# Attention with rounded weights: results of two steps rounded together, probabilities turned a step later

## The reference, cut to what the change touches

Four layers of attention and feed-forward run in one launch. The change lies in layer 2's attention: 16 heads on the input itself and 16 on a second sequence, with weights and inputs rounded to fp8. The joined results are clipped and rounded to fp8 before the last projection.

## Time and profile before

| what | value |
|---|---|
| time, median of 3 runs (lowest to highest) | 1773.34 us (1770.59 to 1778.77) |
| the profiled execution, and its span | 1777.32 us, 1775.5 us |
| busy in the span: PE, DVE, ACT, POOL | 87%, 73%, 48%, 34% |
| this stage: first and last matmul of scores | 543.1 us, 966.3 us |
| first and last matmul of the last projection | 573.5 us, 978.5 us |
| one filler matmul (128x512 bf16, line 47) | 379 ns |
| POOL idle before the normalising of L2848, from 640 us on | 58.8 us |

### The profile page before, as it was taken

The page is one execution under the profiler, slowest core; times in us unless marked ns, Lnnn a source line. Parts: engine busy times, 40 slices in busy tenths (PEclk is TensorE's granted clock), DMA queues, the critical chain, the costliest instruction groups (busy, mean ns, idle before and its releaser), DMA issues. The chain is left out here.

```text
span 1775.5 us, 29487 instructions
## 1 busy us (share of the span) xinstructions
PE 1538.3 (87%) x9280; PEld 1132.8 (64%) x9322; DVE 1301.0 (73%) x3620; ACT 854.9 (48%) x2491; POOL 608.7 (34%) x734
## 2 busy tenths in 40 slices
PE   4999899895578888888888999999888999899994
PEld 3454344463246667666776687888775776788883
DVE  6779697798878899898988347576555444478877
ACT  3255485573546677667776132333331222345452
POOL 1100000675647778887875310111013001221000
PEclk9899999997689999999999999999999999899997
DMA  4356200200929100000000600000046332532200
GB/s 166 101 150 208 82 0 1 90 1 7 240 81 364 40 1 2 1 1 1 1 1 1 210 17 14 17 13 19 7 163 173 100 108 78 206 104 98 78 28 13
DMA packets 103401, 132.50 MB, mean 75 GB/s; under 512 B 13968, under 2 KB 88945, under 8 KB 99281
## 3 DMA queue, kind: packets, MB, share of 16 engines
q1 hardware_dynamic: 87488, 106.23, 18.7%
q0 software_dynamic: 8992, 18.23, 4.0%
q10 hardware_dynamic: 6768, 6.16, 1.0%
HBM read 85.75 MB, written 46.94 MB: 75 GB/s over the span
## 5 line engine op out<-in xcount | busy, mean ns | idle before, releaser
L309 POOL TENSOR_TENSOR g_next_rstd<-g_next_ve,g_minus_half 128x1 f32<-128x1 f32 (+3 forms) x14 | 10.7, 762 | 380.7 <-DVE g_next_ve L299 364.1
L2520 PE MATMUL l2fa_psQ<-l2fa_xT,l2f_home 128*128 128x128 f32 x1024 | 121.5, 277 | 0.0
L2520 PEld LDWEIGHTS l2fa_psQ<-l2fa_xT,l2f_home 128*128 128x128 f32 x1024 | 118.3, 194 | 2.4 <-DMA l2f_home<-in_L2f_kvT 1.1
L3026 ACT ACTIVATE l2x_probs<-l2x_psS,l2x_nmax 128x128 f32<-128x128 f32 x256 | 91.0, 375 | 13.7 <-DVE l2x_nmax L2945 13.6
L3319 POOL TENSOR_TENSOR route_rrms<-route_vrms,g_minus_half 128x1 f32<-128x1 f32 x8 | 5.7, 706 | 253.4 <-DVE route_vrms L3341 253.4
L2857 POOL TENSOR_TENSOR l2x_vsm<-l2x_vraw,l2x_smooth_row 128x512 f32<-128x512 f32 x64 | 91.7, 1432 | 0.0
L2848 POOL TENSOR_TENSOR l2x_probs<-l2x_probs,l2x_rtotal 128x512 f32<-128x512 f32 x64 | 66.6, 1041 | 70.3 <-DVE l2x_rtotal L2951 70.3
L3901 POOL DMA_INDIRECT routed_rows<-rows,route_slot_of x32 | 31.8, 995 | 148.7 <-DMA rows<-moe_yg 136.9
L1649 ACT ACTIVATE l2fa_probs<-l2fa_psS,l2fa_bias 128x128 f32<-128x128 f32 x128 | 45.3, 366 | 76.3 <-DVE l2fa_bias L1633 76.3
L3168 PEld LDWEIGHTS l2x_psS<-l2x_kT,l2x_qT 128*128 128x128 f32 x512 | 66.5, 193 | 22.9 <-issue 21.6
L1097 POOL TENSOR_TENSOR l1a_probs<-l1a_probs,l1a_rtotal 128x512 f32<-128x512 f32 x64 | 65.3, 1042 | 26.9 <-DVE l1a_rtotal L1135 26.9
(11 more groups left out here) (569 smaller groups left out, 4602.8 us busy)
## 6 DMA issues: line engine op xcount, KB each, us to landing
rows<-g_row SPq DMA_DIRECT2D x1, 18304.0 KB, 60.5
kT_ctx<-l0f_late SPq DMA_DIRECT2D x32, 256.0 KB, 2.4
v_ctx<-l0f_late SPq DMA_DIRECT2D x32, 256.0 KB, 2.4
l3a_kT<-kT_ctx SPq DMA_DIRECT2D x8, 1024.0 KB, 4.9
l3a_v<-v_ctx SPq DMA_DIRECT2D x8, 1024.0 KB, 4.8
l0f_wrow<-in_L_ffn_w SPq DMA_DIRECT2D x12, 512.0 KB, 4.5
moe_xg<-rows SPq DMA_DIRECT2D x47, 128.0 KB, 2.0
rows<-moe_yg ACTq DMA_DIRECT2D x47, 128.0 KB, 1.7
```

Of the source, the lines that this page charges most:

```text
L2520: last = nc.tensor.matmul(psQ[bank][:, j, :], w[:, c, h * HD:(h + 1) * HD], xT[u][:, c, :], start=(c == 0), stop=(c == KC - 1))
L3026: last = nc.scalar.activation(probs[:, n % 2, j, :], psS[:, j, :], ACT.Exp, bias=nmax[:, n % 2, j:j + 1], scale=1.0, accum_out=total[:, n ...
```

```diff
--- before.py
+++ after.py
@@ -2754,16 +2754,15 @@
         kve, qve, qbias = T.sb("kve", [P, 4]), T.sb("qve", [P, 4]), T.sb("qbias", [P, 4])
         krstd, qrstd = T.sb("krstd", [P, 2, 4]), T.sb("qrstd", [P, 2, 4])
         kn, qn = T.sb("kn", [P, 2, 4, HD]), T.sb("qn", [P, 2, 4, HD])
-        qT = T.sb("qT", [P, 4, 4, P])
+        qT = T.sb("qT", [P, 3, 4, P])
         kT = T.sb("kT", [P, 2, 4, P])
         vraw = T.sb("vraw", [P, 2, 4, HD])
         vsm = T.sb("vsm", [P, 3, 8, HD])
         nmax, total, rtotal = T.sb("nmax", [P, 2, 4]), T.sb("total", [P, 2, 4]), T.sb("rtotal", [P, 2, 4])
         probs = T.sb("probs", [P, 2, 4, P])
         pT = T.sb("pT", [P, 2, 4, P])
-        cc = T.sb("cc", [P, 2, 4, P], BF16)
-        cl, cm, cr = T.sb("cl", [P, 4, P], BF16), T.sb("cm", [P, 4, P], BF16), T.sb("cr", [P, 4, P], BF16)
-        catT = T.sb("catT", [P, 2, 4, P], BF16)
+        cc = T.sb("cc", [P, 3, 8, P], BF16)
+        cm = T.sb("cm", [P, 8, P], BF16)
         psP = [T.ps(f"psP{u}", [P, 4, P]) for u in range(3)]
         psN = T.ps("psN", [P, 4, P])
         psX = psN[:, :, :].bitcast(BF16).rearrange("p j t -> p (j t)").rearrange("p (k t) -> p k t", t=P)
@@ -2795,7 +2794,7 @@
 
         def steps(one):
 
-            for t in range(N + LAG + 4):
+            for t in range(N + LAG + 7):
                 one(t, t - LAG)
 
         with nc.Block() as block:
@@ -2862,10 +2861,10 @@
 
                 def one(t, n):
                     b, i = divmod(t, NQ)
+                    if 1 <= t <= N:
+                        query_rstd(t - 1)
                     if 0 <= n < N:
                         normalise(n)
-                    if 1 <= t <= N:
-                        query_rstd(t - 1)
                     if keys_at(t):
                         key_rstd(t)
                     if t < N and t % 2:
@@ -2950,18 +2949,18 @@
                     wait(dve, normed, n - 1)
                     nc.vector.reciprocal(rtotal[:, n % 2, :], total[:, n % 2, :]).then_inc(inverted, 1)
 
-                def clip_values(n):
-                    dve.wait_ge(cc_ready, n + 1)
-                    o.step(nc.vector.tensor_scalar(cl[:, :, :], cc[:, n % 2, :, :], FP8_MAX, -FP8_MAX, ALU.min, ALU.max))
-                    o.step(nc.vector.tensor_scalar(cm[:, :, :].bitcast(U16), cl[:, :, :].bitcast(U16), EXPONENT16, None,
+                def clip_pair(j):
+                    dve.wait_ge(cc_ready, 2 * j + 2)
+                    pair = cc[:, j % 3, :, :]
+                    o.step(nc.vector.tensor_scalar(pair, pair, FP8_MAX, -FP8_MAX, ALU.min, ALU.max))
+                    o.step(nc.vector.tensor_scalar(cm[:, :, :].bitcast(U16), pair.bitcast(U16), EXPONENT16, None,
                                                    ALU.bitwise_and))
 
-                def round_values(n):
+                def round_pair(j):
+                    pair = cc[:, j % 3, :, :]
                     o.step(nc.vector.tensor_scalar(cm[:, :, :], cm[:, :, :], FP8_LEAST, GRID16, ALU.max, ALU.mult))
-                    o.step(nc.vector.tensor_tensor(cr[:, :, :], cl[:, :, :], cm[:, :, :], ALU.add))
-                    wait(dve, y_done, n - 1)
-                    nc.vector.tensor_tensor(catT[:, n % 2, :, :], cr[:, :, :], cm[:, :, :], ALU.subtract)\
-                        .then_inc(cat_ready, 1)
+                    o.step(nc.vector.tensor_tensor(pair, pair, cm[:, :, :], ALU.add))
+                    nc.vector.tensor_tensor(pair, pair, cm[:, :, :], ALU.subtract).then_inc(cat_ready, 1)
 
                 def add(b):
                     dve.wait_ge(y_done, NQ * (b + 1))
@@ -2970,8 +2969,8 @@
 
                 def one(t, n):
                     b, i = divmod(t, NQ)
-                    if n >= 4 and (n - 4) % NQ == NQ - 1:
-                        add((n - 4) // NQ)
+                    if n >= 7 and (n - 7) % NQ == NQ - 1:
+                        add((n - 7) // NQ)
                     if 1 <= t <= N:
                         query_variance(t - 1)
                     if 0 <= n < N:
@@ -2980,9 +2979,11 @@
                         key_norm(t - 1)
                     if keys_at(t):
                         key_variance(t)
-                    if 0 <= n - 2 < N:
-                        clip_values(n - 2)
-                        round_values(n - 2)
+                    if 0 <= n - 4 < N + 1:
+                        if n % 2 == 0 and n - 4 < N:
+                            clip_pair((n - 4) // 2)
+                        elif n % 2:
+                            round_pair((n - 5) // 2)
                     if 0 <= n + 1 < N:
                         maxima(n + 1)
                     if 1 <= t <= N and not on_act(t - 1):
@@ -3001,7 +3002,7 @@
                         elif i == 4:
                             apply_scales(b + 1)
                     if 0 <= t - N < len(NEXT_PAIRS):
-                        dve.wait_ge(added, B - 1)
+                        dve.wait_ge(added, NEXT_PAIRS[t - N].stop)
                         L.variance(dve, o, G.x, NEXT_PAIRS[t - N], L.var_ready["l2fa"], rms_eps=1e-6)
 
                 dve.wait_ge(W.consts_made, W.CONSTS)
@@ -3039,8 +3040,8 @@
                 def copy_queries(t):
                     norm = 2 if cross(t) else 0
                     act.wait_ge(q_turned, t + 1)
-                    wait(act, s_ready, t - 3)
-                    nc.scalar.activation(qT[:, t % 4, :, :], psN[:, :, :], ACT.Identity,
+                    wait(act, s_ready, t - 2)
+                    nc.scalar.activation(qT[:, t % 3, :, :], psN[:, :, :], ACT.Identity,
                                          bias=W.head_bs[:, norm:norm + 1], scale=W.head_ws[:, norm:norm + 1])\
                         .then_inc(q_copied, 1)
 
@@ -3070,8 +3071,8 @@
 
                 def copy_output(n):
                     act.wait_ge(o_ready, n + 1)
-                    wait(act, cat_ready, n - 1)
-                    nc.scalar.copy(cc[:, n % 2, :, :], psO[:, :, :]).then_inc(cc_ready, 1)
+                    wait(act, y_done, n - 5)
+                    nc.scalar.copy(cc[:, n // 2 % 3, 4 * (n % 2):4 * (n % 2) + 4, :], psO[:, :, :]).then_inc(cc_ready, 1)
 
                 def one(t, n):
                     b, i = divmod(t, NQ)
@@ -3080,11 +3081,11 @@
                     if 2 <= t < N + 2:
                         copy_queries(t - 2)
                     if 0 <= n - 1 < N:
-                        copy_output(n - 1)
+                        copy_turned(n - 1)
+                    if 0 <= n - 2 < N:
+                        copy_output(n - 2)
                     if t < N and t % 2:
                         copy_values(t)
-                    if 0 <= n < N:
-                        copy_turned(n)
                     if 1 <= t <= N and on_act(t - 1):
                         query_norm(t - 1)
                     if keys_at(t - 1):
@@ -3165,7 +3166,7 @@
                     pe.wait_ge(k_copied, n // 2 + 1)
                     wait(pe, probs_ready, n)
                     for j in range(4):
-                        last = nc.tensor.matmul(psS[:, j, :], qT[:, n % 4, j, :], kT[:, n // 2 % 2, 2 * (n % 2) + j // 2, :],
+                        last = nc.tensor.matmul(psS[:, j, :], qT[:, n % 3, j, :], kT[:, n // 2 % 2, 2 * (n % 2) + j // 2, :],
                                                 start=True, stop=True)
                     last.then_inc(s_ready, 1)
 
@@ -3187,16 +3188,22 @@
 
                 def output(n):
                     b, i = divmod(n, NQ)
-                    pe.wait_ge(cat_ready, n + 1)
+                    if n % 2 == 0:
+                        pe.wait_ge(cat_ready, n // 2 + 1)
                     if i == 0:
                         wait(pe, added, b)
                     for j in range(4):
-                        last = nc.tensor.matmul(psY[:, :], catT[:, n % 2, j, :], W.wproj[:, 4 * i + j, :],
+                        last = nc.tensor.matmul(psY[:, :], cc[:, n // 2 % 3, 4 * (n % 2) + j, :], W.wproj[:, 4 * i + j, :],
                                                 start=(i == 0 and j == 0), stop=(i == NQ - 1 and j == 3))
                     last.then_inc(y_done, 1)
 
                 def one(t, n):
                     b, i = divmod(t, NQ)
+                    if n == N:
+                        pe.wait_ge(v_copied, N // 2)
+                        keep_busy(nc, G, psP[0][:, :, :], 8)
+                    if 0 <= n - 1 < N:
+                        turn(n - 1)
                     if t == 2:
                         keep_busy(nc, G, psT[:, :, :], 9)
                     if 2 <= t < N + 2:
@@ -3205,11 +3212,6 @@
                         keys_or_values(t)
                     if 0 <= n + 1 < N:
                         scores(n + 1)
-                    if n == N - 1:
-                        pe.wait_ge(v_copied, N // 2)
-                        keep_busy(nc, G, psP[0][:, :, :], 8)
-                    if 0 <= n < N:
-                        turn(n)
                     if t == 1:
                         keep_busy(nc, G, psT[:, :, :], 7)
```

(8 more changed lines are left out.)

## The result

The changed kernel takes 1799.72 us (1797.02 to 1802.27, four runs) against 1772.72 us before: ratio 1.0138, 95% interval 1.0117 to 1.0159. It is slower by 27 us, where 24 us of gain were forecast.

What follows compares the result with a forecast made beforehand. The prediction took VectorE, nearest to full in the attention, to set the step: 29 us saved less 5 us of drain, about 24 us, from 1773.3 to 1750 us, range 1735 to 1768 us.

Steps and rivals of the forecast that it cites:

- A pair of steps is rounded in about 2.8 us, so 29 us are saved.: VectorE's rounding in the attention: 2.8 us per two steps instead of 3.70, saving 29 us over 32 pairs.
- GpSimd doing the query deviations first only shortens a wait and makes room.: In the attention, query deviations before the normalising shorten TensorE's 29.1 us idle before turning the queries, making room for VectorE's saving.
- That order adds little gain of its own, as the gain is VectorE's.: GpSimd's new order in the attention adds little itself, since TensorE has only one to two tenths free.
- Turning the probabilities a step later removes TensorE's wait for them.: In the attention, TensorE's 8.7 us idle before turning the probabilities goes almost wholly.
- The longer drain costs about 4.5 us.: End of the attention stage: three more draining steps, each with four fillers of 0.379 us, add about 4.5 us.
- The strongest way to the other side: the rounding falls on steps already crowded, nothing is saved, and the drain leaves 1782 us.: Attention: 1.8 us of rounding joins VectorE's key and query normalising; no saving, longer drain, 1782 us; chance of slower 0.09.

## Why the prediction was wrong

The main cause is that VectorE's rounding now runs at the same time as GpSimd's wide multiplications, and the two hold each other up: the one that starts second takes longer. In the changed kernel 42 of the 64 rounding additions, of 1,024 elements each, started behind a GpSimd instruction over 512 elements, and all 42 took over 1 us; the 16 that met none took 0.69 us. With GpSimd's two multiplications cut to one column and their time filled with narrow powers, in the unchanged order, the changed kernel took 1755.6 us in place of 1799.7 us. The kernel before, treated alike, took 1775.1 us, about as untreated (1772.7 us). By these runs the meetings of the two engines cost 44 us, and without them the change would have gained 18 to 20 us.

- *A pair of steps is rounded in about 2.8 us, so 29 us are saved.* This term failed. Its prices, 0.41 us for a scalar operation and 0.69 us for an addition, came from rows in which GpSimd was at a narrow power. Undisturbed they hold: with the wide work cut and its time filled in, the five instructions sum to 84.1 us, against 32 pairs at the forecast 2.61 us, 83.5 us. In the changed kernel they sum to 130.7 us, above the 114.4 us before.
- *GpSimd doing the query deviations first only shortens a wait and makes room.* This is the step that failed at the root. The order of an engine off the critical path also sets what runs beside VectorE, and which of the two starts first. Before, the narrow deviations ran during most of the rounding; 30 of 128 additions met a wide multiplication, 29 of them ahead of it, and only one took over 1 us. With the old order put back in the changed kernel the additions fell from 1.27 and 1.22 us on average to 0.74 and 0.72 us and the time to 1775.9 us. The new order alone in the kernel before gave 1865.7 us.
- *That order adds little gain of its own, as the gain is VectorE's.* This failed too. With the old order back, rounding in pairs saved 26 us of VectorE's work (114.4 to 88.1 us) and yet no time: TensorE still stood idle 30.5 us before the turning of the queries (29.1 us before the change), and what the stage saved, 6.3 us, the longer drain took back. With the new order and narrow powers this idle time was 5.3 us and the kernel 20 us faster than with the old order. So by these runs the new order does shorten the wait, as forecast, and the gain that the change could have hangs on it, but it brings the meetings.
- *Turning the probabilities a step later removes TensorE's wait for them.* It fell from 8.7 to 2.8 us, as forecast, and to nothing with the old order back; with the powers in place of the wide work it was 11.8 us. The wait for the queries, forecast to shrink, rose from 29.1 to 41.0 us in the changed kernel, because VectorE was late with them.
- *The longer drain costs about 4.5 us.* Right in size: 12.2 us before and 16.6 us after, from the last scores to the last projection. How close it came is partly luck: with the same three added steps it was 3.4 us more than before under the powers and 6.1 us more with the old order.
- *The strongest way to the other side: the rounding falls on steps already crowded, nothing is saved, and the drain leaves 1782 us.* The side was right and the mechanism was not. The kernel with narrow powers rounds on the same steps and was still 1.0% faster than the kernel before. The figure does not follow from its terms either: 4.5 us on 1773.3 us is 1778 us.

The Trainium skill, "SBUF — State Buffer", section "Who interferes with whom", says that a VectorE instruction with two inputs in SBUF (against a GpSimd instruction that reads SBUF), or a scalar operation in one of the fast modes that use two ports, contends with GpSimd for a shared pair of SBUF ports, which the one issued first holds for its whole instruction while the other waits. The traces agree on wide instructions: additions lengthen (0.69 to 1.42 us in the changed kernel), and so do scalar operations (0.29 to 1.41 us in the kernel before with the two multiplications cut), and it is the one that starts second. They differ on the narrow powers, which read SBUF too: with powers in place of the wide work, 52 of the 64 additions ran beside one and all took 0.69 to 0.70 us. That the port is the place, no row shows by itself.

## What to carry to other kernels

When an engine's order is changed, look in the timeline for what will then run beside VectorE's SBUF-to-SBUF work, not only for the waits it shortens, and for which of the two starts first. Take the price of a VectorE instruction from a row whose neighbour on GpSimd is the one it will have after the change. Where wide GpSimd work can be put beside VectorE instructions that a trace shows undisturbed (here the key normalising, which reads PSUM: 0.39 us on average beside a wide multiplication in the changed kernel, 0.40 us without one), the new order may be worth keeping; no run here tries that.

## What the runs showed of the hardware

- The length of a GpSimd instruction alone did no harm: powers over 3 or 4 elements take about 1 us and left additions at 0.69 to 0.70 us, while a 1.04 us multiplication over 512 elements made one 1.42 us. Whether the width or the kind of operation makes the difference stays open: no run has a wide power, and the multiplications cut to one column were short (0.33 us on average for the normalising, 0.20 us for the scaling).
- GpSimd is held up as well when it starts second: in the changed kernel the 18 scalings of the values that started during an addition took 1.71 to 1.73 us, the others 1.27 us in the median. Before, 29 started during an addition of 0.42 us and took 1.42 to 1.55 us, and these additions kept their length.
- One pair of lines swapped on an engine that is busy 34% of the span cost 92 us in one version of the kernel, and 24 us in the other (1775.9 to 1799.7 us).
